# Finer order of the fronts and a norm, a second bank plan behind the heads, and a 1:1 split of the scan's products between VectorE and GpSimd

**Profile.** One profiled execution on the slowest core, in us unless ns is written; L12 is line 12 of the kernel. 1 busy time (PEld: TensorE's weight loads), 2 busy tenths in 40 slices (PEclk: granted clock), 3 DMA queues, 4 the chain that ended last, 5 costly groups with the idle time before them and its releaser, 6 DMA issues.

```text
span 1607.7 us, 26372 instructions
## 1 busy us (share of the span) xinstructions
PE 1315.1 (82%) x8624; PEld 679.9 (42%) x8624; DVE 966.8 (60%) x1916; ACT 901.4 (56%) x1643; POOL 805.4 (50%) x751
## 2 busy tenths in 40 slices
PE   4566677977999999999877896784896888884696
PEld 1222245863223223232233685342784333332585
DVE  4999893755654645546344577545453787747353
ACT  6988642545665665656550455632683466662483
POOL 0777454642765755656607462015584033335484
PEclk8899979989999999999987998896898899995798
DMA  9999913249999500000021222001222012211233
GB/s 263 166 68 175 24 37 115 74 111 182 61 167 98 2 1 1 1 1 1 1 105 48 70 72 71 1 14 40 72 71 67 13 41 53 53 48 47 64 81 102
DMA packets 240613, 107.83 MB, mean 67 GB/s; under 512 B 108642, under 2 KB 232162, under 8 KB 239460
## 3 DMA queue, kind: packets, MB, share of 16 engines
q1 hardware_dynamic: 230500, 85.55, 39.2%
q0 software_dynamic: 9984, 20.60, 3.8%
HBM read 35.79 MB, written 68.21 MB: 65 GB/s over the span
## 4 chain that ended last, share of the span: by engine, by line
PE 60%; DVE 16%; POOL 6%; issue 5%; ACT 5%; DMA 4%; SPq 2%; DVEq 0%; POOLq 0%; ACTq 0%
PE P L527 14%; PE P L1372 8%; PE P L1356 5%; POOL s_slots L1155 4%; DVE WK L462 4%; PE P L963 3%; PE P L1331 3%; DVE WK L2124 3%; PE P L984 2%; PE P L962 2%; PE P L964 2%; PE P L1387 2%; PE P L1380 2%; PE P L1893 2%; PE P L1948 2%
## 5 line engine op out<-in xcount | busy, mean ns | idle before, releaser
L1170 POOL DMA_INDIRECT s_outs<-WK x184 | 220.9, 1201 | 142.1 <-ACT WK L1054 102.3
L1508 POOL TENSOR_TENSOR WK<-WK 128x1024 f32<-128x1024 f32 x96 | 226.2, 2356 | 58.3 <-ACT WK L1457 57.9
L1548 DVE TENSOR_REDUCE y<-P 128x2 f16<-128x1024 f32 x128 | 157.6, 1231 | 150.9 <-PE P L1331 150.9
L1155 POOL DMA_INDIRECT s_slots<-WK x128 | 126.2, 986 | 133.7 <-DVE WK L839 98.0
L527 PE MATMUL P<-WK,w_hl 128*128 128x256 f16 (+1 forms) x1380 | 174.8, 281 | 3.9 <-issue 1.3
L1457 ACT ACTIVATE WK<-P 128x512 f32<-128x512 f32 x256 | 138.9, 595 | 50.6 <-PE P L1359 50.6
L527 PEld LDWEIGHTS P<-WK,w_hl 128*128 (+1 forms) x1380 | 133.8, 106 | 30.2 <-issue 12.4
L1372 PE MATMUL P<-WK 128*64 128x512 f32 x512 | 138.1, 618 | 0.2 <-ACT WK L1457 0.2
L962 PE MATMUL P<-w_hl,WK 128*128 (+1 forms) x644 | 124.2, 222 | 8.0 <-DVE WK L1119 7.6
L2124 DVE CUSTOM_DVE_ANT_0 WK<-P,WK 128x128 bf16<-128x128 f32 (+3 forms) x256 | 110.4, 487 | 27.6 <-PE P L1910 27.5
L2026 ACT ACTIVATE WK<-P 128x1024 f32<-128x1024 f32 (+3 forms) x128 | 87.3, 707 | 70.5 <-PE P L1934 70.4
(11 more groups left out here) (273 smaller groups left out, 2818.6 us busy)
## 6 DMA issues: line engine op xcount, KB each, us to landing
s_slots<-blank SPq DMA_DIRECT2D x4, 10270.0 KB, 80.1
WK<-s_slots SPq DMA_DIRECT2D x92, 130.0 KB
WK<-s_outs SPq DMA_DIRECT2D x32, 256.0 KB, 4.9
c_bounce<-raw SPq DMA_DIRECT2D x16, 256.0 KB, 2.0
s_outs<-WK POOLq DMA_INDIRECT x184
s_slots<-WK POOLq DMA_INDIRECT x128, 2.3
raw<-in_f_up SPq DMA_DIRECT2D x1, 2048.0 KB, 7.7
raw<-in_f_down SPq DMA_DIRECT2D x1, 2048.0 KB, 11.9
```

The costliest lines, as they stand in the source:

```text
L1155: nc.gpsimd.indirect_dma_start(s_slots[q], bass.IndirectOffsetOnAxis(ap=s_pos[:, t, i:i + 1], axis=0), rows_u[:, t, i, :], None).then_inc( ...
L1170: nc.gpsimd.indirect_dma_start(s_outs, bass.IndirectOffsetOnAxis(ap=blk_u[:, slot, t, TOK_SLOT:TOK_SLOT + 1], axis=0), s_o[:, ring, t, :], ...
L1508: nc.gpsimd.tensor_tensor(a_sum[:, g % 2, :, :], first, a_pt[:, m % PBUF, :, :], ALU.add)\
L1548: nc.vector.tensor_reduce(out=a_nm[:, g % 2, t, 0:65:64], in_=P[:, 0:2, :], op=ALU.max, axis=AX.X, negate=True).then_inc(a_max_done, 1)
```

**Timings so far.**

| what | value |
|---|---|
| median time of 3 runs | 1609.35 us (1605.63 to 1614.46) |
| the profiled execution's own time | 1609.43 us |
| span in the profile | 1607.7 us |
| busy: PE, DVE, ACT, POOL | 1315.1, 966.8, 901.4, 805.4 us |
| chain that ended last, by engine | PE 60%, DVE 16%, POOL 6%, issue 5%, ACT 5%, DMA 4% |
| L1155, the scatters of rows, in the chain | 4.1% |
| L462, the scan instruction, in the chain | 3.9% |
| last matmuls (L984) | begin at 1592.94 us, take 9.73 us |
| 256 KB store of stage 6 (c_bounce<-raw), issue to landing | 2.0 us |

**Reference program.**

```python
# stage 0: for each batch, channel d and state n, over 512 steps
h = a_t * h + bx_t
y_t = einsum('bdn,bn->bd', h, c_t)          # 16 states n, rows of C
# stages 1 and 3: mixture of experts
y = rmsnorm(layernorm(x)) * rms_w
logits = y @ gate_w.T
vals, idx = top_k(logits, 2); w = softmax(vals)
x = x + layernorm(x) + sum_e w_e * ((silu(y @ W1_e) * (y @ W2_e)) @ W3_e)
# stage 2: attention, then a norm, then the residual
z = xn + (attn @ Wo.T + bo)
x = x + (z - mean(z)) / sqrt(var(z) + eps) * gamma + beta
```

**Change tried.**

- In the scan GpSimd takes every second product (32 of 64 instead of 21), and ScalarE copies the rows of C for them.
- In the fronts of stages 1 and 3 the order of steps on TensorE, ScalarE and VectorE is another: VectorE does scale 0, then for each batch its routing, the scaling of the next batch, and its placing. The first variance of stage 1 waits for three batches of `x` instead of four, that of stage 3 for none beyond its own. Stage 3 has a bank plan of its own (`POST_BANKS`).
- The matmuls that TensorE runs without using their result, ahead of the experts' blocks (`WARM`), go from 32 to 22 in both stages.
- At the end of stage 2 the output projection of the last batch has bank 2 and waits for the last pair of heads only before its last matmul; the norm behind it goes batch by batch, and its first three batches wait only for the residuals of the three earlier batches.
- A load of ScalarE's table ahead of stages 1 and 3 is left out.
- The result is stored in four pieces, each when its batch is done.

```diff
--- before.py
+++ after.py
@@ -283,10 +283,10 @@
         NU = NB * NS
 
         def by_pool(m):
-            return m % 3 == 2
+            return m % 2 == 1
 
         def pool_before(m):
-            return m // 3
+            return m // 2
 
         def wait_g(eng, m):
 
@@ -384,7 +384,7 @@
                     act.wait_ge(m_r_ready, i + q + 1)
                     nc.scalar.activation(P[:, A_BANKS[q], :], m_r[:, (i + q) % 4, :], ACT.Copy, scale=2.0, bias=-1.0)\
                       .then_inc(m_a_ready, 1)
-                for m in (i - 1, i):
+                for m in (i - 1, i) if i + 2 < NU else (i - 1, i, i + 1):
                     if m >= 0 and by_pool(m):
                         k = pool_before(m)
                         act.wait_ge(m_c_ready, m + 1)
@@ -671,10 +671,13 @@
 
 
         EARLY = 3
+        POST_BANKS, LAST_OUT = ((0, 3), (1, 4), (5, 7), (6, 2)), 2
         early = [p for p in layers if p in EARLY_STAGES and p - 1 in phases]
 
         def front_banks(p, c):
 
+            if p == 3 and 2 in phases:
+                return POST_BANKS[c]
             return ((6, 7), (2, 3), (6, 7), (3, 5))[c] if p == 5 and p in early else (c, 4 + c)
 
         def both_first(p, c):
@@ -696,8 +699,8 @@
                   .then_inc(xc_ready, 1)
 
             def variance(c):
-                if c == 0 and p not in early:
-                    pe.wait_ge(x_done, at[p])
+                if c == 0 and p not in early and not (p == 3 and 2 in phases):
+                    pe.wait_ge(x_done, at[p] - 1 if p == 1 else at[p])
                 pe.wait_ge(sq_ready, NB * k + c + 1)
                 nc.tensor.matmul(P[:, front_banks(p, c)[1], :], mean_w[:, :], sq[:, c, :], start=True, stop=True)\
                   .then_inc(var_ready, 1)
@@ -871,7 +874,7 @@
 
             return constants, scaled, route, place, table
 
-        WARM = {1: 32, 3: 32}
+        WARM = {1: 22, 3: 22}
 
         def moe_pe(pe, p):
             q, sw = layers.index(p), p in swiglu
@@ -884,15 +887,22 @@
                     logits(c)
                     ranks(c)
             else:
-                for step in range(NB + 3):
-                    if step < NB:
-                        center(step)
-                    if 0 <= step - 1 < NB:
-                        variance(step - 1)
-                    if 0 <= step - 2 < NB:
-                        logits(step - 2)
-                    if 0 <= step - 3 < NB:
-                        ranks(step - 3)
+                center(0)
+                center(1)
+                variance(0)
+                variance(1)
+                logits(0)
+                center(2)
+                ranks(0)
+                logits(1)
+                variance(2)
+                center(3)
+                ranks(1)
+                logits(2)
+                variance(3)
+                ranks(2)
+                logits(3)
+                ranks(3)
             if p in WARM:
                 pe.wait_ge(s_pos_ready, NB * q + 1)
                 for _ in range(WARM[p]):
@@ -996,15 +1006,16 @@
                     high_rows(c)
                     weight(c)
             else:
-                for step in range(NB + 3):
-                    if step < NB:
-                        square(step)
-                    if 0 <= step - 1 < NB:
-                        roots(step - 1)
-                    if 0 <= step - 2 < NB:
-                        high_rows(step - 2)
-                    if 0 <= step - 3 < NB:
-                        weight(step - 3)
+                square(0)
+                square(1)
+                roots(0)
+                roots(1)
+                for c in range(NB):
+                    high_rows(c)
+                    weight(c)
+                    if c + 2 < NB:
+                        square(c + 2)
+                        roots(c + 2)
             if p == layers[0] and sw:
                 split_weights_act(act, 0, 1, 64, F0_COLS)
             if sw:
@@ -1078,13 +1089,12 @@
             else:
                 start(dve, p)
                 constants()
-                for step in range(NB + 2):
-                    if step < NB:
-                        scaled(step)
-                    if 0 <= step - 1 < NB:
-                        route(step - 1)
-                    if 0 <= step - 2 < NB:
-                        place(step - 2)
+                scaled(0)
+                for c in range(NB):
+                    route(c)
+                    if c + 1 < NB:
+                        scaled(c + 1)
+                    place(c)
             table()
             if p == layers[0] and sw:
                 split_weights_dve(dve, 0, F0_COLS)
@@ -1381,10 +1391,14 @@
                 ins.then_inc(a_misc_ready, 1)
 
             def project_out(b):
-                bank_free("out", b)
-                pe.wait_ge(a_at_done, PAIRS * (b + 1))
+                if b < NB - 1:
+                    bank_free("out", b)
                 for a in range(PAIRS):
-                    ins = nc.tensor.matmul(P[:, MISC, :], wo_w[:, 128 * a:128 * a + 128], a_at[:, a, :],
+                    if b < NB - 1 and a == 0:
+                        pe.wait_ge(a_at_done, PAIRS * (b + 1))
+                    if b == NB - 1 and a in (0, PAIRS - 1):
+                        pe.wait_ge(a_at_done, PAIRS * b + (PAIRS if a else PAIRS - 1))
+                    ins = nc.tensor.matmul(P[:, MISC if b < NB - 1 else LAST_OUT, :], wo_w[:, 128 * a:128 * a + 128], a_at[:, a, :],
                                            start=a == 0, stop=a == PAIRS - 1)
                 ins.then_inc(a_out_done, 1)
 
@@ -1407,8 +1421,26 @@
                     max_row(row_step(s))
                 if den_step(s) is not None:
                     denominators(den_step(s))
-            pe.wait_ge(a_z_done, NB + 1)
-            norm_pe(pe, norm_of["post"][0], xn)
+            k = norm_of["post"][0]
+
+            def center(c):
+                pe.wait_ge(a_z_done, NB + (c == NB - 1))
+                nc.tensor.matmul(P[:, POST_BANKS[c][0], :], center_w[:, :], xn[:, c, :], start=True, stop=True)\
+                  .then_inc(xc_ready, 1)
+
+            def variance(c):
+                pe.wait_ge(sq_ready, NB * k + c + 1)
+                nc.tensor.matmul(P[:, POST_BANKS[c][1], :], mean_w[:, :], sq[:, c, :], start=True, stop=True)\
+                  .then_inc(var_ready, 1)
+
+            center(0)
+            center(1)
+            variance(0)
+            center(2)
+            variance(1)
+            center(3)
+            variance(2)
+            variance(3)
 
         def heads_act(act, p):
             k, singles, boths, lns = norm_of[p]
@@ -1480,7 +1512,26 @@
                 if den_step(s) is not None:
                     reciprocal(den_step(s))
             k, singles, boths, lns = norm_of["post"]
-            norm_act(act, k, True, False, lns)
+
+            def square(c):
+                act.wait_ge(xc_ready, NB * k + c + 1)
+                nc.scalar.activation(sq[:, c, :], P[:, POST_BANKS[c][0], :], ACT.Square).then_inc(sq_ready, 1)
+
+            def root(c):
+                act.wait_ge(var_ready, NB * k + c + 1)
+                nc.scalar.activation(rstd[:, c, :], P[:, POST_BANKS[c][1], :], ACT.Ln, scale=1.0, bias=const(K_LN))\
+                  .then_inc(ln_ready, 1)
+                act.wait_ge(ln_ready, NB * lns + c + 1)
+                nc.scalar.activation(rstd[:, c, :], rstd[:, c, :], ACT.Exp, scale=-0.5).then_inc(rstd_ready, 1)
+
+            square(0)
+            square(1)
+            root(0)
+            square(2)
+            root(1)
+            square(3)
+            root(2)
+            root(3)
 
         def heads_pool(pool, own, p):
 
@@ -1557,7 +1608,7 @@
             def residual(b):
                 dve.wait_ge(a_out_done, b + 1)
                 xb = xn[:, b, :]
-                nc.vector.scalar_tensor_tensor(out=xb, in0=P[:, MISC, :], scalar=a_bo, in1=xb,
+                nc.vector.scalar_tensor_tensor(out=xb, in0=P[:, MISC if b < NB - 1 else LAST_OUT, :], scalar=a_bo, in1=xb,
                                                op0=ALU.add, op1=ALU.add).then_inc(a_z_done, 1)
 
             for s in range(FIRST_STEP, LAST_STEP + 1):
@@ -1574,7 +1625,7 @@
             k, singles, boths, lns = norm_of["post"]
             for c in range(NB):
                 dve.wait_ge(rstd_ready, NB * singles + c + 1)
-                own.link(nc.vector.scalar_tensor_tensor(out=xn[:, c, :], in0=P[:, c, :], scalar=col("gamma"),
+                own.link(nc.vector.scalar_tensor_tensor(out=xn[:, c, :], in0=P[:, POST_BANKS[c][0], :], scalar=col("gamma"),
                                                         in1=rstd[:, c, :], op0=ALU.mult, op1=ALU.mult))
                 nc.vector.scalar_tensor_tensor(out=x[:, c, :], in0=xn[:, c, :], scalar=col("beta"),
                                                in1=x[:, c, :], op0=ALU.add, op1=ALU.add).then_inc(x_done, 1)
@@ -2282,9 +2333,10 @@
                 causal_sp(sp, 6)
```

(9 more changed lines are left out.)

**Effect.** Run time went down by 1.3%.

| | before | changed |
|---|---|---|
| median time | 1611.90 us (1605.63 to 1615.17, 4 runs) | 1593.63 us (1585.31 to 1595.94, 4 runs) |
| ratio of times | | 0.9874, 95% interval 0.9844 to 0.9903 |
| profiled execution: time, span | 1609.43, 1607.7 us | 1592.81, 1591.1 us |
| busy: PE, DVE, ACT, POOL | | 1303.3, 962.4, 904.4, 815.6 us |

What follows compares the result with a forecast made beforehand. The prediction took the chain of waits as the bound, touched at five places: 4 (scan) + 5.5 (front 1) + 6.5 (end of stage 2) + 6.5 (front 3) + 1.5 (store) = 24 us, 1585 us; with some loss 1587 us, range 1579 to 1597 us.

Steps and rivals of the forecast that it cites:

- The scan: Scan: VectorE gives away 11 products, 7.3 us; ScalarE gets 11 copies, 6.5 us; both end about level, 4 us saved.
- The front of stage 1: Before the first scatter VectorE leaves out one scaling and one routing: 5.5 us saved, and the gain stays for later batches.
- The end of stage 2: Projection matmuls fill the 2.17 us pause ahead of them, perhaps reaching the higher clock sooner; 2.5 us counted.
- The norm and the front of stage 3: Norm starts beside the projection, 4 us; the same reordering in stage 3's front, 5.5 us; table load, 1 us.
- The last store: End of the kernel: the last store, a quarter of the size behind the last batch, saves 1.5 us.
- The other side: ScalarE limits the scan, 13 us; fewer warming matmuls lose 5 us per expert stretch; about 1609 us; within 0.5% 0.06, slower 0.02.

**Why the prediction was nearly right, and where it was not.**

**The total.** A sum of 24 us and a time of 1587 us, range 1579 to 1597 us, were forecast; measured were 1593.63 us, 18.3 us less than before by the medians and 1.26%, some 20 us, by the ratio. The main cause is the one forecast: the first scatter of both mixtures starts earlier after the stage ahead of it, 19.6 to 14.8 us in stage 1 and 33.1 to 22.5 us in stage 3, 15.4 us together, where the whole lead at the start of the experts of stage 3 is 20.9 us. GpSimd's 32 scatters then take the same time before and after (40.5 and 40.4 us in stage 1, 39.2 and 39.4 us in stage 3), so the lead in the first becomes a lead in the last. With the old order of steps alone put back, these starts came 6.4 and 5.0 us later and the kernel took 1601.75 us, 8 us more. The parts of the sum were less right than the total. Read from the profiles, with stretches of lower clock set aside, they are some 3.1 us (scan), 2.7 (front of stage 1, as it reaches the experts), 1.9 (pause), 2.0 (norm), 7.2 (front of stage 3) and 1.8 (store), 18.7 us where 24 were summed. This is an estimate; that it comes near the 18.3 us is in part chance, for executions of one kernel lie some 10 us apart, and what is lost in the later stages (told at the end) is not in it.

**The scan: size about right, wrong reason.** The prediction cut VectorE's 7.3 us to 4 us because ScalarE, with eleven more copies, would be about level. The stage ended 4.1 us earlier, of which 1.0 us was there before its first step. But ScalarE was busy for 111.9 of 125 us only and did not bind. A product given away saves 0.36 us and not its 0.66 us: the input product behind it shares a ring of two buffers with the scan and must wait for the scan issued just before it, 1.35 us after that scan's start, where the product started after 1.13 us. 11 times 0.36 us is 4.0 us, but the steps gave only 1.9 us, because the input product waited longer for TensorE's row of B (2.8 us in all, 1.0 us before); the end of the scan, behind the last input product, gave another 1.2 us (7.1 to 5.9 us) that nobody had counted. With a ring of four buffers the wait was gone, a step without the product took 1.73 instead of 1.95 us, and the scan ended 6.8 us earlier; the kernel took 1582.49 us. The step that failed was to put the shortfall down to ScalarE and to take the mean duration of an instruction as what its removal saves. That 4 us were forecast and 4.1 us came is luck: 1.0 + 1.9 + 1.2 us.

The Trainium skill, VectorE: DVE Perf Modes, section "The DRAIN you can't avoid", says of a chain of copies that a semaphore after each costs nothing extra. For the pair of instructions here the trace shows a cost: 1.35 us from the scan's start to an instruction that waits for the scan, 1.13 us to the same instruction without that wait. The measurement decides here.

**The front of stage 1: right, but 2 us were given back.** 5.5 us were forecast from leaving a scaling and a routing out of the way of the first placing; 4.8 us came. In a second execution of the kernel before, the first scatter came 21.3 us after the scan and not 19.6 us, which would make it 6.4 us; but the 1.7 us between them are a stretch in which TensorE had a granted clock of 0.68 instead of 1.00. That the gain would stay up to the experts is the step that failed: they started only 2.7 us earlier relative to the scan. A 2 MB load for the next stage, freed by a split of weights that moved earlier by only 2.7 us (240.83 to 238.15 us), had landed when the last scatter went out at 252.09 us; now the last scatter goes out at 243.13 us, inside it, and lands together with its end, after 4.62 instead of 2.48 us. With the load issued later it landed after 2.33 us. The Trainium skill, DMA: Bandwidth & Descriptors, section "Queues, rings and completion order", says that each DMA engine takes its queues in turn, a packet at a time. A small transfer on one queue would then share the engines with a big one on another; the landings agree with that.

**The end of stage 2.** The pause of 2.2 us ahead of the projection was forecast to be filled, and perhaps a faster clock to come of it; 2.5 us were counted. The two profiles show 4.3 us from the heads' last sum to the projection's end (14.3 to 10.0 us). Only about 2 of them are the change's: with the pause put back the stretch took 11.9 us, and in a second execution of the kernel before 11.9 us as well. The other 2.4 us are a stretch of low clock (0.50 granted for 8 us, the lower of its two levels) in the first profile of the kernel before that its second profile did not have. Whether the filled pause also brings a faster clock stays open: two kernels without it took 8.3 us here.

**The norm and the front of stage 3.** 4 + 5.5 + 1 = 10.5 us were forecast, and 10.6 us appear in the two profiles from the projection's end to the first scatter (8.9 us against the second execution of the kernel before). The parts are other than forecast. The norm batch by batch brought 2.0 us instead of 4: with the old norm put back the next front's first centering started 9.2 us after the projection, as in the kernel before, and not 7.3 us. The order of the front brought 5.0 us. The missing table load and the first variance, which no longer waits for four batches, brought 2.2 us together where 1 us was counted for the load and nothing for the wait: from the first centering to the first variance it is 2.1 instead of 4.25 us. The last 1.7 us are not the change's: the two executions of the kernel before differ by them, and the granted clock in this front was 0.59 over 4 us in one (833 to 837 us) and 1.00 in the other. The pieces come from different executions and so add up to a little more than 10.6 us.

**The last store.** 1.5 us forecast, 1.8 us measured (4.3 to 2.5 us behind the last addition).

**What did not happen.** The other side had ScalarE as the scan's limit and 5 us lost in each expert stretch because TensorE runs ten warming matmuls fewer. From the experts' first matmul in stage 1 to the start of stage 2 the two kernels took 103.1 and 103.0 us. At the experts' start in stage 3 the first 18 products took 4.03 us before and 4.01 us after.

**What stays open.** The lead of 20.9 us at the experts' start in stage 3 is 14.8 us at the last matmul. That stretch, which the change does not touch, took 709.6 and 713.1 us in the two profiles of the kernel before, and 712.2 to 718.2 us in the six profiles that have the change or nearly all of it. Executions of one kernel differ there by as much as is in question: the second profile of the kernel before is 3.4 us slower there than the first, so a part of the loss is chance. Two places speak for more than chance. From the first scatter of stage 5 to its experts' first matmul both profiles of the kernel before took 61.7 us and five of the six others 63.3 to 63.5 us, with TensorE busy for 32.6 instead of 30.9 us for the same matmuls; but the kernel with the 2 MB load issued later, which has all the rest of the change, took 61.6 us. And 64 matmuls at the start of stage 6 took 27.75 us in both profiles of the kernel before, at a granted clock of 1.00 in the first, and 29.17 to 30.69 us in all six others, 30.67 us at 0.90 in the changed kernel. Nothing in the diff touches them, and why the clock should fall just there was not found. Of the 6.1 us, then, some 3 to 4.6 us stand at these two places and may belong to the change, through the clock; this is not shown, and the rest is within what executions differ by.

**What to carry to other kernels.**

What an instruction costs an in-order engine is read as the distance between the starts of its neighbours with and without it, not as its mean duration; then look which wait it had hidden. Where a train of equal transfers ends a stage, only the start of the first counts, so put all that the first one needs in front of everything else. A train that ends earlier can run into a transfer that nobody had to think of before: look at what is in flight at its new end. And before a difference of 2 us between two single profiles is put down to a change, look at the granted clock of that stretch in both, or profile the old kernel again.

**What the runs showed of the hardware.**

- A VectorE instruction of 128x512 starts 1.13 us after the start of a 1.21 us scan, so they overlap by some 0.08 us; one that waits for that scan's end starts after 1.35 us.
- The last scatter of 128 rows, issued into a running 2 MB load, landed after 4.5 to 5.4 us, otherwise after 2.3 to 2.5 us.
- The same projection of 16 matmuls took 10.02 and 8.51 us in two executions of the same kernel, and 7.1 to 8.8 us in the kernels without the pause, by where the granted clock fell.
- With the same order of steps the first scatter of stage 1 came 19.6 us after the scan where the granted clock stayed at 1.00, and 21.3 us after it in two executions with 0.68 and 0.73 over 4 us.
